# Two blocks of a transformer kernel joined into one, with expert weights loaded beside the last batch

## What was changed

Both parts are in one block: each engine goes on to its expert part without a barrier and waits for named semaphores instead. The engine functions of the expert layer become plain functions that the dense layers call. SyncE loads experts 0 to 8 into the ring (`sync_first`) in the last batch's step, ahead of that batch's store of rows and its zero fills, and experts 9 to 15 after the scatters. For that the ring's first nine places overlap only dense tensors that are no longer used then, so the SBUF allocations are in another order. GpSimd makes its index tables (`gpsimd_first`) ahead of the last batch's scatters; TensorE and VectorE make theirs when the last slots are ready; ScalarE waits for the scatters before its first row load. The hardware loop is gone: `every_block` writes out all 95 blocks.

```diff
                 load_context_rows(c)
             if e_too:
                 load_rows(e)
+            if not c_too:
+
+                for u in range(2):
+                    sp.wait_ge(chunk_stored[u], 16 * (experts.early + 1))
+                experts.sync_first(sp)
...
         all_steps(step)
         sp.wait_ge(s["x3_stored"], BATCH * 16)
         sp.wait_ge(s["zeros_out"], (2 * BATCH + 2) * 16)
+        for u in range(2):
+            sp.wait_ge(chunk_stored[u], 16 * (EXPERTS + 1))
+        sp.wait_ge(s["xn_stored"], BATCH * TT * TOPK * 16)
+        experts.sync(sp)
 
     @block.gpsimd
     def _(pool):
...
         all_steps(step)
+        experts.gpsimd_first(pool)
         for tt in range(TT):
             scatter_rows(BATCH - 1, tt)
-        pool.wait_ge(s["xn_stored"], BATCH * TT * TOPK * 16)
+        pool.wait_ge(s["x3_stored"], BATCH * 16)
+        pool.wait_ge(s["zeros_out"], (2 * BATCH + 2) * 16)
+        experts.gpsimd(pool)
 
     @block.scalar
     def _(act):
...
         for u in range(2):
             store_chunk(CHUNKS - 2 + u, u)
-        for u in range(2):
-            act.wait_ge(chunk_stored[u], 16 * (EXPERTS + 1))
+        act.wait_ge(s["zeros_out"], (2 * BATCH + 2) * 16)
+        act.wait_ge(s["xn_stored"], BATCH * TT * TOPK * 16)
+        experts.scalar(act)
 
     @block.tensor
     def _(pe):
...
         total_magnitudes((0, 1))
         all_steps(step)
+        pe.wait_ge(s["slots_ready"], BATCH)
+        experts.tensor(pe)
 
     @block.vector
     def _(dve):
...
         all_steps(step)
-
-
-def expert_layer(nc, scope, sb, sem, bank, ident16, ones16, member_sum, acc_dram, xs_dram, w16_dram, out_d):
+        experts.vector(dve)
+
+
+def expert_layer(scope, sb, sem, bank, ident16, ones16, member_sum, acc_dram, xs_dram, w16_dram, out_d):
 
     def t(name, shape, dt):
         return sb(name, shape, dt, scope)
 
     UNROLL, AHEAD, XBUFS = 8, 3, 4
-    LOOPED = (NBLK - AHEAD - XBUFS) // UNROLL * UNROLL
-    assert LOOPED == NBLK - AHEAD - XBUFS
 
     Y_READY, Y_OUT = 1, 2
     LOADING = 2
 
+
+    EARLY = 9
+    ring = t("ring", [P, RING, 2, 2, CHUNK], F16)
+    y32 = t("y32", [P, XBUFS, DM], F32)
+    xT = t("xT", [P, XBUFS, 2, FT, P], F16)
...
-    block = scope.enter_context(nc.Block())
-
-    def every_block(eng, step):
-
-        for n in range(UNROLL):
-            step(n, n, True, True, True)
-        with eng.Fori(1, LOOPED // UNROLL) as i:
-            for u in range(UNROLL):
-                step(UNROLL * i + u, u, True, True, True)
-        for n in range(LOOPED, NBLK):
-            step(n, n % UNROLL, n + 1 < NBLK, n + AHEAD < NBLK, False)
-
-    def added(eng, n, u, back):
-
-
-        if isinstance(n, int):
-            if n >= back:
-                eng.wait_ge(acc_done[n % 2], ((n - back) // 2 + 1) * 16)
-        else:
-            eng.wait_ge(acc_done[u % 2], (n - u) * 8 + (u // 2 - back // 2 + 1) * 16)
+
+    def every_block(step):
+
+        for n in range(NBLK):
+            step(n, n % UNROLL, n + 1 < NBLK, n + AHEAD < NBLK, n + AHEAD + XBUFS < NBLK)
+
+    def added(eng, n, back):
+
+
+        if n >= back:
+            eng.wait_ge(acc_done[n % 2], ((n - back) // 2 + 1) * 16)
 
     def loads(n, u):
 
         return n * (16 // XBUFS) + 16 - u * (16 // XBUFS)
 
-    @block.sync
-    def _(sp):
-        def load(e):
-            sp.dma_start(ring[:, e % RING], w16_dram[2 * e + 2:2 * e + 4].rearrange(
-                "h p (s n) -> p h s n", s=2)).then_inc(ring_loaded[e % 4], 16)
-
-        def relay(e):
-            sp.wait_ge(ring_loaded[e % 4], 16 * (e // 4 + 1))
-            sp.sem_inc(s["weights_ready"], 1)
-
-        for e in range(RING):
-            load(e)
+    def load(sp, e):
+        sp.dma_start(ring[:, e % RING], w16_dram[2 * e + 2:2 * e + 4].rearrange(
+            "h p (s n) -> p h s n", s=2)).then_inc(ring_loaded[e % 4], 16)
+
+    def relay(sp, e):
+        sp.wait_ge(ring_loaded[e % 4], 16 * (e // 4 + 1))
+        sp.sem_inc(s["weights_ready"], 1)
+
+    def sync_first(sp):
+        for e in range(EARLY):
+            load(sp, e)
             if e >= LOADING:
-                relay(e - LOADING)
-        for e in range(RING - LOADING, RING - 1):
-            relay(e)
+                relay(sp, e - LOADING)
+
+    def sync(sp):
+        for e in range(EARLY, RING):
+            load(sp, e)
+            relay(sp, e - LOADING)
+        relay(sp, RING - LOADING)
         sp.wait_ge(s["tables_ready"], 1)
         for e in range(RING, EXPERTS):
             freed = sp.value_load(freed_i[0:1, e - RING:e - RING + 1], min_val=1, max_val=NBLK + Y_READY)
             sp.wait_ge(s["y_ready"], freed)
-            load(e)
-            relay(e - 1)
-        relay(EXPERTS - 1)
+            load(sp, e)
+            relay(sp, e - 1)
+        relay(sp, EXPERTS - 1)
...
-        for n in range(UNROLL):
-            slot = step(n, n, slot, True, True)
-        with pe.Fori(1, LOOPED // UNROLL) as i:
-            slot, _ = weights(UNROLL * i)
-            for u in range(UNROLL):
-                slot = step(UNROLL * i + u, u, slot, True, True)
-        slot, _ = weights(LOOPED)
-        for n in range(LOOPED, NBLK):
+        for n in range(NBLK):
             slot = step(n, n % UNROLL, slot, n + 1 < NBLK, n + AHEAD < NBLK)
 ```

More of the change, by code:

```diff
@@ L8 @@
+from collections import namedtuple
 from contextlib import ExitStack
@@ L65 @@
 LEFT_LOW_LAST = ((HI, HI), (HI, LO), (LO, HI))
+Experts = namedtuple("Experts", "sync_first early sync gpsimd_first gpsimd scalar tensor vector")
 def pair_width(hp):
@@ L117, in build @@
         member_sum = sb("member_sum", [P, EXPERTS], F16)
+        with ExitStack() as sparse:
+            experts = expert_layer(sparse, sb, sem, bank, ident16, ones16, member_sum, acc_dram, xs_dram, w16_dram,
+                                   out_d)
         with ExitStack() as dense:
@@ L122, in build @@
                          wo_d, bo_d, w1_d, w3_d, w2_d, rw_d, gu_d, da_d, db_d, q_dram, k_dram, m_dram,
-                         padbias_dram, acc_dram, zeros_dram, ctxT_dram, xs_dram, w16_dram)
-        with ExitStack() as sparse:
-            expert_layer(nc, sparse, sb, sem, bank, ident16, ones16, member_sum, acc_dram, xs_dram, w16_dram, out_d)
+                         padbias_dram, acc_dram, zeros_dram, ctxT_dram, xs_dram, w16_dram, experts)
 def dense_layers(nc, dense, sb, sem, bank, ident, ident16, ones16, member_sum,
@@ L130, in dense_layers @@
                  wo_d, bo_d, w1_d, w3_d, w2_d, rw_d, gu_d, da_d, db_d, q_dram, k_dram, m_dram, padbias_dram,
-                 acc_dram, zeros_dram, ctxT_dram, xs_dram, w16_dram):
+                 acc_dram, zeros_dram, ctxT_dram, xs_dram, w16_dram, experts):
     def t(name, shape, dt, scope=dense):
         return sb(name, shape, dt, scope)
+    PROBS = 6
     wq16 = t("wq16", [P, 2, FT, DM], F16)
@@ L140, in dense_layers @@
     wv16 = t("wv16", [P, 2, FT, KVW], F16)
+    xin = t("xin", [P, TT, DM], F32)
+    ctxT_raw = t("ctxT_raw", [P, FT, SEQ], F32)
+    xTf16 = t("xTf16", [P, 2, FT, SEQ], F16)
+    ctxT16 = t("ctxT16", [P, 2, FT, SEQ], F16)
+    q16 = t("q16", [P, 2, FT, SEQ], F16)
+    k16 = t("k16", [KVW, 2, SEQ], F16)
+    q_stack = t("q_stack", [ROWS_B, HEADS, SEQ], F16)
+    k_stack = t("k_stack", [ROWS_B, GROUPS, SEQ], F16)
+    probs = t("probs", [P, PROBS, 1024], F32)
+    mask_q = t("mask_q", [P, TT, SEQ], F16)
+    mask_k = t("mask_k", [P, TT, SEQ], F16)
+    v_ones = t("v_ones", [P, TT, GROUPS, 32], F32)
+    row_max = t("row_max", [P, 2 * TT, HEADS], F32)
+    m16 = t("m16", [TT * HEADS, 3, P], F16)
+    m_rest = t("m_rest", [TT * HEADS, P], F32)
     wo16 = t("wo16", [P, 2, FT, DM], F16)
+    xres = t("xres", [P, TT, DM], F32)
     rw16 = t("rw16", [P, 2, FT, EXPERTS], F16)
-    w1t = t("w1t", [P, FT, HPAD], F16)
-    w3t = t("w3t", [P, FT, HPAD], F16)
-    w2t = t("w2t", [P, HT, DM], F16)
     half_s1 = t("half_s1", [P, 1], F32)
@@ L151, in dense_layers @@
     bo_row = t("bo_row", [P, DM], F32)
-    mask_q = t("mask_q", [P, TT, SEQ], F16)
-    mask_k = t("mask_k", [P, TT, SEQ], F16)
     neg_half = t("neg_half", [P, TT], F32)
[L156 to L162, removed]
     before = t("before", [P, P], F16)
@@ L182, in dense_layers @@
     chunk_stored = [sem(f"chunk_stored{u}") for u in range(2)]
[L184 to L189, removed]
     part_sums = t("part_sums", [P, 3, FT], F32)
@@ L194, in dense_layers @@
     s12 = t("s12", [P, 1], F32)
-    m16 = t("m16", [TT * HEADS, 3, P], F16)
     statsf = t("statsf", [P, TT, 6], F32)
@@ L218, in dense_layers @@
     rstd = t("rstd", [P, TT], F32)
[L219 to L222, removed]
     biased_scores = probs[:, 0, 0:512].bitcast(F16).rearrange("p (u n) -> p u n", u=4)
@@ L261, in dense_layers @@
     w_out = chunks[:, 2 * CHUNK:].bitcast(F16).rearrange("p (u s n) -> p u s n", u=2, s=2)
+    w1t = t("w1t", [P, FT, HPAD], F16)
+    w3t = t("w3t", [P, FT, HPAD], F16)
+    w2t = t("w2t", [P, HT, DM], F16)
+    nothing = t("nothing", [1, 5], F32)
```

(58 more changed lines are left out.)

## The computation

```python
x = x + _L0_xattn_ref(_layernorm(x), ctx_2048, ...)        # 8 batches x 256 tokens, width 512
x = x + _L0_ffn_ref(_layernorm(x), w1, w3, w2)             # ternary weights
x = x + _L1_xattn_ref(_layernorm(x), ctx_2048, ctx_2048)   # softmax over channels
x = x + _L1_ffn_ref(_layernorm(x), router_w, gate_w, up_w, down_w)

def _L1_ffn_ref(hidden_states, router_w, gate_w, up_w, down_w):
    # H, I, E = 512, 192, 32; TOP_K = 4
    probs = jax.nn.softmax(x @ router_w.T, axis=-1)
    rw, sel = jax.lax.top_k(probs, TOP_K)
    rw = rw / jnp.sum(rw, axis=-1, keepdims=True)
    def body(acc, expert):
        gw, uw, dw, e = expert
        w_tok = jnp.sum(jnp.where(sel == e, rw, 0.0), axis=-1)
        h = jax.nn.silu(x @ gw.T) * (x @ uw.T)
        return (acc + w_tok[:, None] * (h @ dw.T), None)
```

## The kernel as it stood

| what | value |
|---|---|
| time, median of 3 runs | 1451.06 us (1448.24 to 1454.78) |
| the profiled execution | 1457.25 us, its span 1455.5 us |
| TensorE busy | 1155.4 us (79% of the span) |
| VectorE busy | 854.3 us (59%) |
| ScalarE busy | 545.6 us (37%) |
| GpSimd busy | 642.0 us (44%) |
| bytes moved by DMA | 279.85 MB, mean 192 GB/s |

### Profiler output for the unedited kernel

One profiled execution on the slowest core, in us unless ns is written; L12 is line 12 of the kernel. 1 busy time (PEld: TensorE's weight loads), 2 busy tenths in 40 slices (PEclk: granted clock), 3 DMA queues, 4 the chain that ended last, 5 costly groups with the idle time before them and its releaser, 6 DMA issues. The chain is left out here.

```text
span 1455.5 us, 25278 instructions
## 1 busy us (share of the span) xinstructions
PE 1155.4 (79%) x7838; PEld 669.5 (46%) x7839; DVE 854.3 (59%) x3205; ACT 545.6 (37%) x1005; POOL 642.0 (44%) x680
## 2 busy tenths in 40 slices
PE   3487997988988987988997877740888999999970
PEld 2143644644644644644644533510554555555540
DVE  6876865866856956855855844252444545555532
ACT  3332264364263263263254254240233333333330
POOL 2111553754654654653643643752134445444440
PEclk9588998999998998998999998875899999999995
DMA  8817338548648638638538615545999998777769
GB/s 307 202 36 179 127 132 205 215 135 214 230 132 209 213 130 197 221 130 189 197 116 199 212 60 188 197 134 226 387 357 332 250 261 187 140 135 136 133 95 346
DMA packets 137634, 279.85 MB, mean 192 GB/s; under 512 B 15165, under 2 KB 50693, under 8 KB 137162
## 3 DMA queue, kind: packets, MB, share of 16 engines
q1 hardware_dynamic: 74170, 120.97, 28.5%
q10 hardware_dynamic: 44304, 115.09, 23.2%
q0 software_dynamic: 19072, 42.68, 14.8%
HBM read 174.75 MB, written 117.32 MB: 201 GB/s over the span
## 5 line engine op out<-in xcount | busy, mean ns | idle before, releaser
L1752 PE MATMUL bank<-ring,xT 128*128 x1140 | 219.0, 329 | 18.1 <-issue 14.9
L533 POOL TENSOR_TENSOR chunks<-chunks 128x512 f16<-128x512 f32 (+1 forms) x192 | 192.2, 1030 | 71.6 <-ACT chunks L684 71.4
L1208 DVE CUSTOM_DVE_ANT_0 probs<-bank,mask_q 128x256 f16<-128x256 f32 x512 | 189.6, 419 | 30.3 <-issue 28.0
L1673 POOL DMA_INDIRECT acc_dram<-y,index x95 | 147.7, 1555 | 29.6 <-issue 20.9
L660 ACT ACTIVATE probs<-bank 128x1024 f32<-128x1024 f32 x128 | 128.5, 1027 | 75.4 <-PE bank L922 67.1
L1752 PEld LDWEIGHTS bank<-ring,xT 128*128 128x128 f16 x1140 | 107.9, 98 | 102.1 <-issue 60.3
L900 PE MATMUL bank<-k_stack,q_stack 65*128 65x256 f16 x512 | 108.8, 298 | 36.2 <-DVE row_max L1208 24.8
L1783 PE MATMUL bank<-ring,hT 128*128 x475 | 118.0, 379 | 0.5 <-DVE hT L1916 0.5
L919 PE MATMUL bank<-mask_k,ident 128*128 128x512 f16 x256 | 101.3, 396 | 19.9 <-DMA q_stack<-m_dram 12.1
L1672 POOL TENSOR_TENSOR last_nothing<-ones 1x1 f16<-1x1 f16 x95 | 18.4, 194 | 215.7 <-ACT y L1704 116.2
L1008 PE MATMUL bank<-late,w1t 128*128 128x256 f16 x704 | 102.9, 295 | 3.6 <-ACT late L708 3.3
(11 more groups left out here) (246 smaller groups left out, 2160.3 us busy)
## 6 DMA issues: line engine op xcount, KB each, us to landing
w_dram<-chunks ACTq DMA_DIRECT2D x66, 640.0 KB, 3.5
ring<-w_dram SPq DMA_DIRECT2D x32, 1280.0 KB, 10.6
x_rows<-xs_dram ACTq DMA_DIRECT2D x95, 264.0 KB, 4.0
chunks<-gu ACTq DMA_DIRECT2D x64, 384.0 KB, 4.7
xs_dram<-zeros_dram SPq DMA_DIRECT2D x8, 1056.0 KB, 15.2
q_stack<-q_dram SPq DMA_DIRECT2D x32, 256.0 KB, 8.3
chunks<-da ACTq DMA_DIRECT2D x32, 256.0 KB, 5.4
chunks<-db ACTq DMA_DIRECT2D x64, 128.0 KB, 5.3
```

The source lines that it names most:

```text
L533: ins = pool.tensor_tensor(dst, src, high, ALU.subtract)
L1208: last = dve.tensor_tensor_reduce(out=biased_scores[:, 2 * (u % 2) + r], in0=bank[:, 6 + u % 2, r * SEQ:(r + 1) * SEQ], in1=mask_q[:, qt, ...
L1673: pool.indirect_dma_start(out=acc_dram[u % 2], out_offset=bass.IndirectOffsetOnAxis(ap=index[:, u], axis=0), in_=y32[:, u % XBUFS, :], in_ ...
L1752: last = pe.matmul(bank[:, 2 + u % 2, 0:GU], xT[:, u % XBUFS, lp, ft, :], columns(slot, ft // 2, rp, ft % 2 * GU, GU), start=(ft == 0 and ...
```

## Measured

New time over old: 0.9733, so faster.

The changed kernel takes 1414.21 us (median of 4 runs, 1410.14 to 1419.16), beside 1452.92 us for the kernel before in its four runs (1448.24 to 1468.49). The ratio is 0.9733, with a 95% interval of 0.97 to 0.9767: it is faster by 38.7 us.

What follows compares the result with a forecast made beforehand. The prediction took TensorE at the last batch's end to be bound by a chain, not its own work. Its terms, -15 - 12 - 3 + 6 = -24 us, led from 1451 to 1427 us, range 1410 to 1441 us.

Steps and rivals of the forecast that it cites:

- The transition: From last scatter to first transpose of the expert part: tables and barrier leave the chain, first transpose 15 us earlier.
- The landing of the first row: At the expert part's start: the row load, 7 us in competition with ring loads, stays in the chain.
- The loop: In the expert loop: TensorE's 14.9 us of issue waits are mostly loop turns; writing out blocks gives 12 us back.
- Less crowding in the expert part: At the first expert blocks: fewer loads compete with them once nine experts load early, worth 3 us.
- The last batch: In the last batch: ScalarE's weight-chunk conversions come later under new traffic and hold back casts attention needs, 6 us lost.
- The strongest way to the other side: Nine loads delay last store and zero fills by 25 us or more, written-out code stalls: 1462 us; slower, chance 0.05.

## Review

### Why the prediction was right in its direction and range, and short in its size

Forecast were 1427 us and a gain of 24 us; measured were 1414.21 us and a gain of 38.7 us. The main cause of the measured gain is not one thing but four of like size. Three are shown by a run that has or lacks them: the new placement of the dense tensors in SBUF (alone 1453.3 to 1442.9 us), nine experts' weights loaded ahead of the expert part (without that 1424.1 instead of 1414.2 us), and the 95 blocks written out (with the loop put back 1423.0 us). The fourth, an expert part that starts without barrier and tables, is shown by the trace, 13.2 us earlier. The first three make 10.4 + 9.9 + 8.8 = 29.1 us, which leaves 9.6 us of the 38.7 us for the last, as far as such prices, each uncertain by some 3 us, may be added.

**The transition, forecast at -15 us.** Right in its mechanism. From the last scatter to the first transpose the trace has 23.77 us before and 10.58 us after, 13.2 us less. With the tables held back until the scatters had landed, and still no barrier, it was 17.32 us: barrier and tables share it equally in the trace, though the time of that kernel, 1416.8 us, was only 2.6 us above the changed one's. The landing of the first row was rightly kept in the sum; it took 6.98 us before and 6.89 us after. The prediction left 0.96 us of issue, 3 us of landing and 7 us for the row in the 23.77 us, which gives 12.8 us and not the 15 us that it counted.

**The loop, forecast at -12 us.** Right within the spread. The issue waits of TensorE fell from 14.9 to 2.1 us. The loop put back cost 8.8 us in time and 10.7 us in its trace, and writing out the blocks of the kernel before, with nothing else changed, brought 8.7 us in time and 15.9 us in the traces' expert part. That this comes near the sum of the gaps is in part chance: in the last four turns, where TensorE sets the pace, a turn cost 2.5 us, and in the six ahead of them, beside the ring loads, almost nothing.

**Less crowding in the expert part, forecast at -3 us.** This is a step that failed, by its size. With the nine loads behind the scatters the kernel took 9.9 us longer. What the forecast missed is that the adds of each array go one at a time. Two blocks take TensorE 7.3 us, and an add lands in 8.7 us while the ring loads fill the DMA engines, which stretched a block to 4.69 us, but in 7.3 us when nine loads are out of the way, with blocks of 3.98 us in the same 80 us. This is read from the waits (ScalarE's for adds fell from 41.4 to 10.6 us there); no run changed the adds. A transfer that lands slower than its consumer works sets the pace.

**The last batch, forecast at +6 us.** This failed too, by its size. The DMA share there rose from 0.63 and 0.29 to 0.96 and 0.73, and the batch took 72.05 us instead of 71.69; with the loads taken out of it, 70.5 us. The mechanism was as forecast: ScalarE's conversions waited for chunk loads that now land in 12.3 instead of 4.9 us, one of them, of 15.12 us, stands on the chain of work that ended last, and TensorE waited 9.1 instead of 7.1 us for ScalarE's casts. It was worth 2 us, not 6.

**The placement, not forecast at all.** This is the largest miss: the diff moves the dense tensors, and the prediction had no term for that. Before, `q_stack` and five other large tensors start at 32 modulo 64 bytes of a partition. With one tensor of 32 bytes moved from ahead of them to behind them, and no other edit, the kernel before went from 1453.5 to 1444.2 us, and the transfers into `q_stack` landed in 7.4 instead of 8.3 us. With a second such tensor moved, so that `probs`, `shared` and `chunks` start at 0 modulo 64 as well, it took 1441.7 us. The whole new placement alone took 1442.9 us. How the start acts on the time is not shown beyond these transfers, and one execution with the two tensors moved took 1454.1 us although `q_stack` landed in 7.4 us.

**The strongest way to the other side, 1462 us,** was that the nine loads delay the last store and that written-out code stalls for its instructions. Neither was seen: the last store came 72.05 instead of 71.69 us after the kept load, and TensorE's issue waits fell. The instruction queues moved 1.13 and 0.43 MB instead of 0.77 and 0.34 MB.

The two misses on the early loads go the same way: forecast at a loss of 3 us in all, they gained 9.9 us. The placement adds 10 us; the transition gave 2 to 5 and the loop, by time, about 3 us less than forecast. So it is by the width of the range, and not by its terms, that the forecast held the time: about a quarter of the gain came from something that it did not contain.

### What to carry to other kernels

Read a diff for where its tensors lie, not only for what it runs: before other work, print the start of each large tensor that transfers write in pieces of some hundred bytes, and put the small tensors where they leave those starts at a multiple of 64 bytes; here one moved line was worth 9 us of 1453, and two were worth 12. That 64 bytes is what counts is known from this kernel alone, so time it. Where a chain of transfers runs one at a time beside a compute loop, compare its landing time under load with the loop's pace, since bytes moved out of that stretch are worth most where the landing is above the pace. What a loop costs is to be read where the engine sets the pace, not as an average over stretches that wait for something else. And cut two traces at shared events before explaining a difference: the cut showed at once that a quarter of this one lay where nobody had looked.

### What the runs showed of the hardware that was not expected

- Transfers into an SBUF tensor that starts at 32 modulo 64 bytes landed in 8.3 and 8.2 us (two kernels), into one that starts at 0 modulo 64 in 7.3 or 7.4 us (seven kernels, the changed one among them), for the same transfers. The Trainium skill, "DMA: Bandwidth & Descriptors", section "How a descriptor splits into AXI transactions", starts the first transaction of a descriptor at the 256-byte boundary below it and lets the bytes fetched in vain cost as well. Applied to the target, its count (an estimate) gives a piece of 512 bytes from byte 51392 (192 past a boundary) 22 beats of 32 bytes and one from 77152 (96 past it) 19; the trace shows the first landing sooner, in 7.3 against 8.3 us.
- A collision of a VectorE cast with four GpSimd operations stretched it from 0.69 to 4.28 us, and the idle time that it gave TensorE was followed by a granted clock of 0.66 over 10 us. It stands in both traces with the old placement, and the step around it is 5 to 6 us longer in them than in the seven others.
- One turn of the hardware loop left a gap of up to 1.7 us on TensorE, 13.9 us in 16 gaps. Eight blocks in a turn took 31.8 us where TensorE set the pace, and 29.2 us written out: about 2.5 us a turn.
